# Compact attention, and grouped experts in one pass with gates spread by DMA and an fp32 second product

## The chip, the core and the metric

The kernel runs on one core of a Trainium2 chip. The metric is the device time of one execution, in microseconds. Each engine of the core has its own queue of instructions: PE (TensorE, matmuls; PEld is its weight load), DVE (VectorE), ACT (ScalarE), POOL (GpSimd), SP (SyncE, which issues most DMAs). Engines meet through semaphores: an instruction adds to one when it is done, a queue waits until one has reached a value. PE writes to PSUM; DVE and ACT read PSUM and SBUF, POOL and DMA only SBUF here.

## The reference

An audio tower of four layers on 2048 tokens (64 sequences of 32) of 128 channels. Every layer is `h = h + attn(norm(h)); h = h + ffn(norm(h))`; the attention-like part is another one in every layer (a two-way Mamba, a Mamba-2, softmax attention, a gated recurrence) and so is the feed-forward part (experts of four kinds). The two parts of this case are the experts of layer 0,

```python
w, idx = _gate(x2, gate_w, gate_b)            # 64 experts in 8 groups, 4 groups kept, 8 experts a token
# at most CAP = 256 tokens an expert, later ones dropped
h = jax.nn.silu(einsum('ecd,edm->ecm', xb, w1)) * einsum('ecd,edm->ecm', xb, w3)
yb = einsum('ecm,emd->ecd', h, w2)            # then weighted by w and summed over a token's 8 experts
```

and the attention of layer 2, with 8 heads of 16 channels, over sequences of 32 tokens:

```python
scores = einsum('bhtd,bhsd->bhts', Q, K) / scale
ctx = einsum('bhts,bhsd->bhtd', softmax(scores), V)
y = ctx_joined @ W_o.T + x                    # then a layer norm with gamma and beta
```

## The kernel before

The kernel is one program of stages, each a block in which all five engines have their own list; between blocks stands a barrier. `H` (128 tokens of a tile on the partitions, 16 tiles) is the residual stream; `normalise` writes it, normalised and turned, to `XT` (channels on the partitions, 2048 tokens).

**Experts of layer 0** (`m0r`, `m0x`, `m0a` in the rows). `route_grouped` (L797) computes the router's scores, picks 8 of 64 experts per token and makes a table of gates, `scores`, in which a zero stands where an expert is not taken or is full. `split_gates` (L273) then cuts each gate into three bf16 parts by six operations on DVE; eight groups of transposes (L870) and eight copies on ACT (L881) turn them to `gateT`. Meanwhile SP loads the first four units of weights and POOL splits them into a high and a low fp32r half (`Weights`, L336 and L340).

All experts then run on all tokens, and the gates, mostly zero, do the choice. A unit is two experts, 64 + 64 of their hidden channels on the 128 partitions; 32 units. `gated_experts` (L580) goes over two halves of the tokens, in each over two sections of 16 units, in each over turns of four units in a hardware loop; a unit has two steps of 512 tokens, so 128 steps. A step on PE is `first` (L680): a bf16 product that spreads the gates to the partitions through a selector (L689, to `pg`), three fp32r products to `pa` and three to `pb` (L310 to L312, high times high, low times high, high times low); and two steps behind it `second`: three fp32r products into `acc`. ACT does silu of `pa` (L739) and rounds the gated value to its high half (L745); DVE multiplies by `pb` (L773), by the gates `pg` (L781) and takes the low half (L786). At the end of a half ACT copies `acc` to `OT`; a further stage, `add_turned` (L155), turns it and adds it to `H` (L174).

The last layer's experts (`m3x`) use the same function with `quick=True`: there `second` is one plain fp32 product (L699) of the unsplit weights and `HF`. They are not touched.

**Attention of layer 2** (`t2x`). `attend` (L1166) first makes keys for all tokens (L1255) and values (L1261), then goes over 16 tiles of 128 tokens, four sequences in each. Per tile and for each of 8 heads it makes queries that are zero outside the head (L1267), scores of all 128 by 128 tokens (L1274), of which DVE copies the four diagonal 32x32 blocks (L1350), softmax on DVE and ACT (L1353 to L1367, back into a block-diagonal tile `PB`), eight transposes (L1280), eight context products (L1286), then one transpose (L1294) and the output product (L1298); DVE adds the input (L1373). The pieces of a tile are staggered over four turns of a hardware loop (`staggered`).

## Time and profile before

| | us |
|---|---|
| median of 3 runs (3541.46 to 3542.61) | 3541.78 |
| the profiled execution | 3536.09 |
| its span in the trace | 3534.3 |
| busy in the span: PE, DVE, ACT, POOL | 2676.8, 2605.6, 1452.0, 1345.2 |
| mean granted clock of PE | 0.884 |

The span is what the trace of the profiled execution covers. The granted clock is the share of PE's full speed (2.4 GHz) that the chip grants; 0.50 is 1.2 GHz. Matmuls overlap, so PE's busy time counts more than its time at work: what a product costs in a row of products is read from start to start.

### The profile page before, as it was taken

To read this page: it belongs to the slowest core of one execution; us is meant where nothing else is said; L and a number is where in the kernel's file an instruction comes from. 1 tells how busy PE (TensorE), PEld (TensorE's weight loads), DVE (VectorE), ACT (ScalarE), POOL (GpSimd) and SP (SyncE) were. 2 spreads that over 40 slices of the span, in tenths; PEclk is the share of its full clock that TensorE was granted. 3 is DMA by queue.
4 is the path that set the end of the run, shared out by engine and by line. 5 is a ranking of instruction groups with operands and counts; after the bars stand their busy time and mean duration, and the time that the engine had idled before them with its cause. 6 is when DMAs were issued, how large, how long until landed. Compare 5 with 4: busy or idle time off the path is not lost. (4 is left out here: it accounts for less than half of the span.)

```text
span 3534.3 us, 33370 instructions
## 1 busy us (share of the span) xinstructions
PE 2676.8 (76%) x9719; PEld 1618.9 (46%) x9719; DVE 2605.6 (74%) x3856; ACT 1452.0 (41%) x2279; POOL 1345.2 (38%) x864
## 2 busy tenths in 40 slices
PE   0677677667767837999479885699997779868499
PEld 0223233322323325666338464477776657523355
DVE  5599799579979967878375566588875658659477
ACT  0544444254354313444243432477763257420222
POOL 1199499439939922444216142100000010024132
PEclk9799799879979968999689898699998879879699
DMA  4055054034424301110000000000000000000011
GB/s 123 17 125 113 13 132 107 18 57 113 87 54 111 93 13 32 39 38 27 28 6 0 19 6 4 31 25 19 25 1 10 0 30 19 4 12 12 10 36 39
DMA packets 83027, 145.59 MB, mean 41 GB/s; under 512 B 11584, under 2 KB 29968, under 8 KB 82544
## 3 DMA queue, kind: packets, MB, share of 16 engines
q1 hardware_dynamic: 82384, 143.00, 16.5%
q0 software_dynamic: 512, 1.05, 0.1%
q8 instruction: 57, 0.93, 0.1%
q14 instruction: 74, 0.61, 0.1%
HBM read 141.92 MB, written 2.10 MB: 41 GB/s over the span
## 5 line engine op out<-in xcount | busy, mean ns | idle before, releaser
L546 DVE TENSOR_TENSOR m1x_HS<-m1x_R,m1x_HS 128x512 fp32r<-128x512 f32 x256 | 177.1, 692 | 91.4 <-ACT m1x_HS L512 85.3
L1010 POOL TENSOR_TENSOR g_H<-g_H,t2x_GB 128x2048 f32<-128x2048 f32 x1 | 4.5, 4497 | 575.1 <-SPq L978 575.1
L505 ACT ACTIVATE m1x_R<-m1x_ph,m1s_W 128x512 f32<-128x512 f32 x256 | 176.8, 690 | 102.5 <-PE m1x_ph L312 100.8
L1576 POOL TENSOR_TENSOR t3xs_QH<-t3xs_HS,t3xa_Q 128x1536 f32<-128x1536 f32 x16 | 62.1, 3879 | 365.0 <-DVE t3xs_HS L1562 365.0
L1928 PE MATMUL t0x1fs_acc<-t0x1fs_HC,g_ident 128*128 128x512 f32 x256 | 134.6, 658 | 37.9 <-POOL t0x1fs_HC L2009 37.8
L1928 PE MATMUL t0x0fs_acc<-t0x0fs_HC,g_ident 128*128 128x512 f32 x256 | 133.8, 653 | 38.6 <-POOL t0x0fs_HC L2009 38.4
L1928 PE MATMUL t0x1bs_acc<-t0x1bs_HC,g_ident 128*128 128x512 f32 x256 | 131.9, 646 | 36.5 <-POOL t0x1bs_HC L2009 36.4
L1928 PE MATMUL t0x0bs_acc<-t0x0bs_HC,g_ident 128*128 128x512 f32 x256 | 130.8, 641 | 37.5 <-POOL t0x0bs_HC L2009 37.4
L2009 POOL TENSOR_TENSOR t0x0fs_HC<-t0x0fs_HS,t0x0fs_CB 128x1024 f32<-128x1024 f32 x64 | 150.8, 2445 | 4.8 <-DMA t0x0fs_CB<-t0x0f_bc_rows 3.7
L2009 POOL TENSOR_TENSOR t0x0bs_HC<-t0x0bs_HS,t0x0bs_CB 128x1024 f32<-128x1024 f32 x64 | 149.1, 2360 | 8.8 <-DMA t0x0bs_CB<-t0x0b_bc_rows 3.8
L2009 POOL TENSOR_TENSOR t0x1bs_HC<-t0x1bs_HS,t0x1bs_CB 128x1024 f32<-128x1024 f32 x64 | 149.2, 2361 | 8.4 <-DMA t0x1bs_CB<-t0x1b_bc_rows 3.7
L2009 POOL TENSOR_TENSOR t0x1fs_HC<-t0x1fs_HS,t0x1fs_CB 128x1024 f32<-128x1024 f32 x64 | 148.7, 2351 | 4.9 <-DMA t0x1fs_CB<-t0x1f_bc_rows 3.6
L739 ACT ACTIVATE m0x_S<-m0x_pa 128x512 f32<-128x512 f32 x128 | 76.6, 598 | 176.5 <-PE m0x_pa L312 176.5
L336 POOL TENSOR_TENSOR m0s_WR<-m0s_W,m0s_ZERO 128x384 fp32r<-128x384 f32 x64 | 64.7, 1012 | 216.0 <-PE m0x_acc L312 215.8
L773 DVE TENSOR_TENSOR m0x_T<-m0x_S,m0x_pb 128x512 f32<-128x512 f32 x128 | 88.1, 688 | 58.8 <-PE m0x_pb L312 55.0
L546 DVE TENSOR_TENSOR m2x_HS<-m2x_R,m2x_HS 128x512 fp32r<-128x512 f32 x128 | 88.5, 692 | 56.0 <-ACT m2x_HS L512 53.0
L310 PE MATMUL m1x_ph<-m1s_XR,m1s_WR 128*128 128x512 f32 x256 | 114.0, 445 | 0.0
L505 ACT ACTIVATE m2x_R<-m2x_ph,m2s_W 128x512 f32<-128x512 f32 x128 | 88.3, 690 | 51.9 <-PE m2x_ph L312 51.1
L310 PE MATMUL m1x_py<-m1x_HS,m1s_WR 128*128 128x512 f32 x256 | 107.0, 418 | 1.8 <-DVE m1x_HS L546 1.0
L312 PE MATMUL m1x_ph<-m1s_XR,m1s_WR 128*128 128x512 f32 x256 | 102.2, 399 | 0.0
L311 PE MATMUL m1x_ph<-m1s_XR,m1s_WR 128*128 128x512 f32 x256 | 101.9, 398 | 0.0
L786 DVE TENSOR_TENSOR m0x_HS<-m0x_HF,m0x_HS 128x512 fp32r<-128x512 f32 x128 | 101.6, 795 | 0.1
(932 smaller groups left out, 8276.8 us busy)
## 6 DMA issues: line engine op xcount, KB each, us to landing
t0x0fs_CB<-t0x0f_bc_rows SPq DMA_DIRECT2D x32, 512.0 KB, 6.4
t0x0bs_CB<-t0x0b_bc_rows SPq DMA_DIRECT2D x32, 512.0 KB, 6.5
t0x1fs_CB<-t0x1f_bc_rows SPq DMA_DIRECT2D x32, 512.0 KB, 6.4
t0x1bs_CB<-t0x1b_bc_rows SPq DMA_DIRECT2D x32, 512.0 KB, 6.9
m0s_W<-in_L_units SPq DMA_DIRECT2D x64, 192.0 KB, 2.4
m1s_W<-in_L_w SPq DMA_DIRECT2D x16, 514.0 KB, 3.6
m3s_W<-in_L_units SPq DMA_DIRECT2D x32, 193.0 KB, 2.4
t0x0fs_BB<-t0x0f_bc_rows SPq DMA_DIRECT2D x21, 256.0 KB, 3.6
```

What stands on the lines that cost most here:

```text
L310: pe.matmul(out, lhsT[0], rhs[0], start=start, stop=False, skip_group_check=True)
L311: pe.matmul(out, lhsT[1], rhs[0], start=False, stop=False, skip_group_check=True)
L312: return pe.matmul(out, lhsT[0], rhs[1], start=False, stop=stop, skip_group_check=True)
L336: pool.tensor_tensor(self.WR[:, j, 0, :], self.W[:, j, 0:self.cut], self.ZERO[:, :], ALU.add).then_inc(self.rounded, 1)
L505: a.activation(R[:, s % 4, :], ph[s % 4][:, :], ACT.Relu, bias=W[:, e % RAW, weights.cut + c:weights.cut + c + 1]).then_inc(relu_ready, 1)
L546: v.tensor_tensor(HS[:, s % 4, 1, :], R[:, s % 4, :], HS[:, s % 4, 0, :].bitcast(F32), ALU.subtract).then_inc(low_made, 1)
L739: nc.scalar.activation(S[:, k % 2, :], pa[k % 2][:, :], ACT.Silu).then_inc(s_ready, 1)
L773: nc.vector.tensor_tensor(T2[:, k % 2, :], S[:, k % 2, :], pb[k % 2][:, :], ALU.mult).then_inc(t2_ready, 1)
L786: nc.vector.tensor_tensor(HS[:, k % 2, 1, :], HF[:, k % 2, :], HS[:, k % 2, 0, :].bitcast(F32), ALU.subtract).then_inc(low_made, 1)
L1576: nc.gpsimd.tensor_tensor(QH[:, j % 2, 0:SPLIT], HS[:, j % 2, 0:SPLIT], Q[:, 0:SPLIT], ALU.mult).then_inc(qh_pool, 1)
L1928: mm = pe.matmul(acc[:, dh, :], ident[:, :], HC[:, m % 3, dh, :], start=False, stop=False, skip_group_check=True)
L2009: nc.gpsimd.tensor_tensor(HC[:, m % 3, :, :], HS[:, m % 5, :, :], rows, ALU.mult).then_inc(hc_made, 1)
```

## The change

*Routing.* `split_gates` goes. `scores` itself is turned, four groups of 64 rows, and copied by ACT to `GT_rows` in fp32; SP stores each group to a DRAM table `gate_rows` (64 experts by 2048 tokens). The weights' split covers 256 columns in place of 384.

*Experts.* `grouped_experts` takes the place of `gated_experts` and `add_turned`: one pass of 32 units by four groups of 512 tokens, 128 steps written out. Before a unit SP loads the two experts' gate rows from DRAM, each spread to 64 partitions, to one of three buffers `GS`; the second product is one fp32 product; four accumulators hold all tokens; turning and adding to `H` stand at the end of the same block.

*Attention.* `attend` goes over eight pairs of tiles, written out. Keys and queries for all tokens come first. POOL spreads a pair's keys over eight heads with a mask (`KM`); a score product has the 32 queries of one sequence as weights and its 8 x 32 masked keys as moving operand, and writes a strip of 32 partitions, so that only wanted scores are made. Values are made per sequence, with the sequence's 32 tokens repeated four times (`XQ`, by ACT), and masked by DVE (`VB`); four transposes turn a pair's probabilities, and 16 context products of 64 weight columns by 32 write the context already turned (`pct`).

```diff
+def grouped_experts(nc, name, H, XR, ident, gate_rows, stored, weights):
...
+            def _(sp):
+                sp.wait_ge(stored, 16 * GROUPS)
+                for u in range(UNITS):
+                    if u >= GB:
+                        sp.wait_ge(gated, GROUPS * (u - GB + 1))
+                    for e in range(2):
+                        sp.dma_start(GS[64 * e:64 * (e + 1), u % GB, :],
+                                     gate_rows[2 * u + e, :].partition_broadcast(64)).then_inc(g_loaded[u % GB], 16)
+                    if u >= 1 and u + RAW - 1 < UNITS:
+                        sp.wait_ge(summed, GROUPS * u)
+                        weights.load(sp, u + RAW - 1, (u + RAW - 1) % RAW)
...
+                def first(s):
+                    u, g = place(s)
+                    j = u % RAW
+                    if g == 0:
+                        pe.wait_ge(w_split, RAW + u + 1)
+                    if s >= 2:
+                        pe.wait_ge(t_ready, s - 1)
+                    x = [XR[:, n, tokens(g)] for n in range(2)]
+                    product(pe, pa[s % 2][:, :], [WR[:, j, n, 0:P] for n in range(2)], x).then_inc(a_ready, 1)
+                    product(pe, pb[s % 2][:, :], [WR[:, j, n, P:2 * P] for n in range(2)], x).then_inc(b_ready, 1)
+                def second(s):
+                    u, g = place(s)
+                    pe.wait_ge(gated, s + 1)
+                    pe.matmul(acc[g][:, :], W[:, u % RAW, 2 * P:3 * P], HF[:, s % 3, :], start=(u == 0),
+                              stop=(u == UNITS - 1), skip_group_check=True).then_inc(summed, 1)
+                for s in range(STEPS + 2):
+                    if s < STEPS:
+                        first(s)
+                    if s >= 2:
+                        second(s - 2)
...
+                def bend(s):
...
+                    v.tensor_tensor(T2[:, s % 2, :], S[:, s % 2, :], pb[s % 2][:, :], ALU.mult).then_inc(t_ready, 1)
+                def gate(s):
...
+                    if g == 0:
+                        dve.wait_ge(g_loaded[u % GB], 32 * (u // GB + 1))
+                    if s >= 3:
+                        dve.wait_ge(summed, s - 2)
+                    v.tensor_tensor(HF[:, s % 3, :], T2[:, s % 2, :], GS[:, u % GB, tokens(g)], ALU.mult).then_inc(gated, 1)
+                for s in range(STEPS + 1):
+                    if s < STEPS:
+                        bend(s)
+                    if s:
+                        gate(s - 1)
...
@@ route_grouped
+                for g in range(GROUPS):
+                    sp.wait_ge(turned_read, g + 1)
+                    s = slice(g * GROUP, (g + 1) * GROUP)
+                    sp.dma_start(gate_rows[:, s], GT_rows[:, s]).then_inc(stored, 16)
...
-                split_gates(nc, link, blocks(scores), [gates[:, :, :, 32 * i:32 * i + 32] for i in range(3)],
-                            blocks(part16), blocks(work)).then_inc(gates_ready, 1)
+                v.tensor_tensor(flat(scores), flat(scores), flat(ahead), ALU.mult).then_inc(gates_ready, 1)
...
@@ attend
+            def _(pool):
+                pool.wait_ge(loaded, 128)
+                for i in range(PAIRS):
+                    if i % 2 == 0:
+                        pool.wait_ge(kq_read, i + 1)
+                    if i >= 2:
+                        pool.wait_ge(sc_made, i - 1)
+                    keys = KT[:, i * W:(i + 1) * W].unsqueeze(1).broadcast_to([P, NH, W])
+                    nc.gpsimd.tensor_tensor(KM[:, i % 2, :, :], keys, spread(HM[:, :], W), ALU.mult).then_inc(km_made, 1)
...
+                def values(i):
...
+                        pe.wait_ge(vb_made, i)
+                    pe.wait_ge(x_spread, i + 1)
+                    for s in range(8):
+                        mm = pe.matmul(pv[:, s // 4, s % 4 * P:(s % 4 + 1) * P],
+                                       XQ[:, i % 2, s, :, :].rearrange("p r l -> p (r l)"), WV[:, :], start=True, stop=True)
+                    mm.then_inc(v_made, 1)
+                def scores(i):
+                    pe.wait_ge(km_made, i + 1)
...
+                    for u in range(2):
+                        for q in range(QUADS):
+                            c = slice(u * P + q * L, u * P + (q + 1) * L)
+                            mm = pe.matmul(psc[i % 2][q * L:(q + 1) * L, u * NH:(u + 1) * NH, :],
+                                           QT[:, i * W + u * P + q * L:i * W + u * P + (q + 1) * L],
+                                           KM[:, i % 2, :, c], start=True, stop=True)
...
+                def context(i):
...
+                            for h in range(2):
+                                mm = pe.matmul(pct[h * 64:(h + 1) * 64, u * P + q * L:u * P + (q + 1) * L],
+                                               VB[:, i * 8 + u * 4 + q, h, :],
+                                               PT[:, i % 2, u * 2 + h, q * L:(q + 1) * L], start=True, stop=True)
...
+                staggered([(values, 0), (scores, 0), (turn_probs, 1), (output, 3), (context, 2)])
...
+                staggered([(spread_x, 0), (exps, 1), (turned_probs, 2), (turned_context, 3)])
...
+                staggered([(softmax_first, 0), (values, 0), (softmax_second, 0), (output, 3)])
```

The three last lines are the orders on PE, ACT and DVE; the number is the lag of a piece in pairs. On DVE `softmax_first` reduces and subtracts the maximum straight out of PSUM, `values` writes `VB`, `softmax_second` sums, inverts and multiplies.

## Rows read from the trace of the kernel before

**Rows 1.** Stretches: busy us (instructions) of engines, granted clock, DMA share, GB/s.

```profile
1352.00:1684.00 332.00, 315.88 (x1284) 215.06 (x1283) 267.09 (x384) 146.40 (x259) 140.34 (x120) 0.99 0.12 36
...
2681.00:2808.00 127.00, 115.04 (x944) 110.22 (x944) 81.69 (x208) 46.10 (x81) 0.00 (x0) 0.95 0.00 0
```

**Rows 2.** Order of time in m0x: start, length, engine, line; two gate products.

```profile
1500.46 0.39 PE L689 MATMUL m0x_pg<-m0s_gateT,g_sel 96*128 96x512 bf16 x1
...
1502.76 0.39 PE L689 MATMUL m0x_pg<-m0s_gateT,g_sel 96*128 96x512 bf16 x1
```

**Rows 3.** Order of time in m3x: second product in fp32, next product.

```profile
3404.31 1.02 PE L699 MATMUL m3x_acc<-m3x_HF,m3s_W 128*128 128x512 f32 x2
...
3405.17 0.38 PE L689 MATMUL m3x_pg<-m3s_gateT,g_sel 96*128 96x512 bf16 x1
```

**Rows 4.** View of a tile, DVE in m0x: ns min/median/max, first and last start.

```profile
L781 DVE TENSOR_TENSOR m0x_HF<-m0x_T,m0x_pg x128: 686/686/690, 1354.9 to 1680.2; 128x512 f32<-128x512 f32 x128
...
L786 DVE TENSOR_TENSOR m0x_HS<-m0x_HF,m0x_HS x128: 682/684/1493, 1357.1 to 1681.6; 128x512 fp32r<-128x512 f32 x128
```

**Rows 5.** Order of time, end of routing and start of m0x.

```profile
1339.11 0.69 DVE L275 CAST m0r_part<-m0r_scores 128x1024 bf16<-128x1024 f32 x1
...
1343.28 1.22 DVE L280 TENSOR_TENSOR m0r_gates<-m0r_work,m0r_part 128x1024 f32<-128x1024 f32 x1
...
1347.46 1.09 ACT L881 ACTIVATE m0s_gateT<-m0r_turned 96x512 bf16<-96x512 f32 x2 [0.33 <-PE m0r_turned L870]
...
1350.11 1.09 ACT L881 ACTIVATE m0s_gateT<-m0r_turned 96x512 bf16<-96x512 f32 x2 [0.23 <-PE m0r_turned L870]
...
1352.34 0.38 PE L689 MATMUL m0x_pg<-m0s_gateT,g_sel 96*128 96x512 bf16 x1
```

**Rows 6.** Order of time, end of m0x and m0a.

```profile
1678.96 0.39 PE L312 MATMUL m0x_pb<-m0s_XR,m0s_WR 128*128 128x512 f32 x1
...
1685.39 2.48 DVE L174 TENSOR_TENSOR g_H<-g_H,m0a_turned 128x512 f32<-128x512 f32 x4 [3.14 <-PE m0a_turned L166]
```

**Rows 7.** DMA issues: count, KB each, median us to landing; then landing of t0x0fs_CB.

```profile
m0s_W<-in_L_units SPq DMA_DIRECT2D x64, 192.0 KB, 2.4
...
t0x0f_bc_rows<-t0x0fp_BCF SPq DMA_DIRECT2D x1, 256.0 KB, 2.6
...
DMA to landing us min/median/max: 4.7/6.4/15.3
```

**Rows 8.** Stretch at the start of a scan (columns as in rows 1).

```profile
183.00:190.00 7.00, 6.52 (x13) 2.76 (x14) 4.81 (x4) 1.66 (x3) 6.82 (x4) 0.76 0.89 168
```

**Rows 9.** Order of time on PE, part of one tile in t2x.

```profile
2747.80 1.86 PE L1286 MATMUL t2x_pc<-t2x_V,t2x_PT 128*128 x16
2749.50 2.03 PE L1267 MATMUL t2x_pq<-g_XT,t2x_WQ 128*128 x16
2751.37 1.04 PE L1280 MATMUL t2x_ppt<-g_ident,t2x_PB 128*128 128x128 f32 x8
```

**Rows 10.** Order of time on PE in t1xft: eight passes of 256 columns.

```profile
1863.08 1.89 PE L2442 MATMUL t1xft_po<-t1xf_WO,t1xft_YT 128*128 128x256 f32 x8
1864.81 0.60 PE L2416 MATMUL t1xft_pyt<-g_ident,t1xft_YG 128*128 128x128 f32 x4
```

**Rows 11.** Order of time: first queries and last add of t2x.

```profile
2680.85 2.05 PE L1267 MATMUL t2x_pq<-g_XT,t2x_WQ 128*128 128x128 f32 x16 [0.69 <-ACT t2x_V L1311]
...
2807.55 0.29 DVE L1373 TENSOR_TENSOR t2x_Y<-t2x_po,t_XN 128x128 f32<-128x128 f32 x1 [4.94 <-PE t2x_po L1298]
```

**Rows 12.** View of a line, POOL: ns min/median/max of one.

```profile
L1576 POOL TENSOR_TENSOR t3xs_QH<-t3xs_HS,t3xa_Q x16: 3856/3881/3889, 3142.9 to 3268.8; 128x1536 f32<-128x1536 f32 x16
```

**Rows 13.** Key products of t2x (order of time); weight loads of t3xg (view of tile).

```profile
2670.33 6.11 PE L1255 MATMUL t2x_pq<-g_XT,t2x_WK 128*128 128x512 f32 x8 [6.71 <-DMA t2x_GB<-in_L_attn_ln_beta]
...
L1440 PEld LDWEIGHTS t3xg_pB<-g_XT,t3xg_W x8: 92/124/151, 3097.6 to 3101.9; 128*16 128x16 f32 x8
...
L1440 PEld LDWEIGHTS t3xg_pA<-t3xg_MID,t3xg_W x8: 181/332/332, 3104.9 to 3109.8; 16*128 16x128 f32 x8
```

More of the change, by code:

```diff
@@ L864, in _ @@
                 pe.wait_ge(gates_ready, 1)
[L865 to L868 removed]
+                for g in range(GROUPS):
+                    if g >= 2:
+                        pe.wait_ge(turned_read, g - 1)
                     for t in range(GT):
[L870 removed]
+                        mm = pe.transpose(turned[g % 2][0:E, t * P:(t + 1) * P], scores[:, g * GT + t, :], ident[:, :])
                     mm.then_inc(turned_ready, 1)
@@ L1263, in _ @@
[L1263 to L1274 removed]
+                pe.wait_ge(loaded, 128)
@@ new lines, in _ @@
+                for n in range(2 * GROUPS):
+                    if n >= 2:
+                        pe.wait_ge(kq_read, n - 1)
+                    g = n // 2
+                    pe.matmul(pv[:, n % 2, :], (WK, WQ)[n % 2][:, :], XT[:, g * GROUP:(g + 1) * GROUP],
+                              start=True, stop=True).then_inc(kq_made, 1)
+                def values(i):
+                    if i == 0:
+                        pe.wait_ge(kq_read, 2 * GROUPS)
+                    else:
+                        pe.wait_ge(vb_made, i)
[4 more added lines that the diff above has]
+                    mm.then_inc(v_made, 1)
@@ L1300, in _ @@
-                staggered(pe, [(queries, 0), (turn_probs, 2), (turn_context, 3), (scores, 0), (output, 3), (context, 2)])
+                    if i >= 1:
+                        pe.wait_ge(o_read, i)
+                    for u in range(2):
+                        mm = pe.matmul(po[:, u, :], CT[:, i % 2, u * P:(u + 1) * P], WO[:, :], start=True, stop=True)
+                    mm.then_inc(o_made, 1)
+                staggered([(values, 0), (scores, 0), (turn_probs, 1), (output, 3), (context, 2)])
```

347 lines of the change are left out of this document (186 added, 161 removed).

## The prediction

> **What bounds the kernel now.** Only two stages of the program are touched, so I first cut the span into stages with the table of stretches. The grouped-experts loop is 332 us long and PE is busy in 316 of it at a granted clock of 0.99; the attention loop is 127 us, PE busy 115, clock 0.95 [rows 1]. DVE (267 and 82) and the others have room. A busy PE is not a PE at its best, so I next read pitches, from start to start, in the order of time. In the expert loop a step without a stall goes from one gate product to the next in 2.30 us [rows 2]: ten products of 512 columns (one for the gates, six first, three second), 0.23 each. Over 128 steps that would be 294 us; the loop has 332, so 38 are stalls (the low half on DVE, which ends last before the second product, the restart of the loop, the change of halves). The rest of the kernel (about 3000 us) has the same code before and after, and stages stand one behind another with a barrier, so what a touched stage saves, the kernel saves.
>
> **Experts, the second product and the gates.** Removed on PE per step: the gate product and three second products, 4 x 0.23 = 0.92. Added: one fp32 product, which runs as two passes. The last expert stage has this very product: the pair starts at 3404.31 and the next product at 3405.17, 0.86 later [rows 3]. So a step is 6 x 0.23 + 0.86 = 2.24 against 2.30: PE's own work hardly shrinks. The gain is that the copy on ACT and the low half on DVE go, 0.68 us at the median and up to 1.49 [rows 4], and with them the chain that PE now waits for.
>
> Does anything else then bind? DVE has two products a step, about 0.69 each [rows 4], 1.4 of 2.24. The first needs PE's second group; DVE runs it, then the gate product of the step before, some 1.8 us after the first products end; PE wants that 2.24 after. So some 0.4 us of slack. The gate product now reads two SBUF tiles, as the removed low half did, whose longest was 1.49 [rows 4], and GpSimd still splits two pieces a unit, narrower ones. If each of 64 pieces held up a gate by 0.5 us beyond the slack once in five, it is 6 us; I take 0, keep 0 to 6, none of it a gain. The new wait on DVE for the gate rows has the next step's first product behind it, and PE behind that.
>
> The whole loop in one pass of 128 steps has no second opening, no change of halves, no loop restarts: 128 x 2.24 = 287.
>
> **Gate rows by DMA.** Each unit of four steps brings 1 MB of gate rows (each of two rows spread to 64 partitions) and 192 KB of weights, 1.25 MB in 4 x 2.24 = 8.96 us. Spread loads in the scan stage moved 168 GB/s with the DMA engines 0.89 busy [rows 8]; 192 KB land in 2.4 us [rows 7], of which I put 1.8 down as fixed (estimate from that row, at 0.6 for the bytes). So a unit's loads need 1.25 MB / 168 = 7.4 us, under 8.96. Their order matters more: SP's queue issues unit u+1's gate rows only behind its wait for the sums of unit u-1 and behind the weights of unit u+3. From that sum to the sum of the first step of unit u+1 there are five steps, 11.2 us, less the gate product, the second product and two hand-overs (0.69 + 0.86 + 0.2): 9.45 us for the rows to land. The estimate is 0.2 + 1.8 + 7.4 = 9.4. It just fits, so I take no stall; this is the thinnest margin of the sum. If the landing takes D, the stall is (D - 9.45) / 2 a unit (it counts in two of the five steps), 32 times.
>
> **Routing, start and end.** The six operations that split the gates go: from 1339.11 to 1344.50 [rows 5], 5.4 us. Of eight groups turned, four are left: their copies ended at 1348.55, so in future at 1343.1. New: four stores to DRAM on SP behind the copies, then SP's wait for them with all gate rows queued behind it. The last store, issued near 1343.2, lands 2.6 later as a like store did [rows 7]; the first megabyte 1.8 + 6.2 after that, at 1353.8. PE starts as before 1.1 us behind the last copy (1351.20 to 1352.34 [rows 5]) plus 0.4 for the store, does three steps' first products and waits; the first sum ends at 1355.5. The 125 sums behind it: 1635.5. The last step then needs two gate products, its sum, a copy, four turns and an add, about 5 us: 1640.5. Now: the last first product starts at 1678.96 and the adds end at 1687.87 [rows 6]. **Experts: 47 us saved.**
>
> **Attention.** Now a tile of 128 tokens takes 127 / 16 = 7.9 us. The change does a pair of tiles at a time: per pair, on PE:
> - values: 8 products of 128 columns, two passes each, 16 passes; sixteen such passes take 2749.50 to 2751.37 [rows 9]: 1.87.
> - scores: 8 products of 32 weights columns by 256, 16 passes. Eight passes of 256 take 1.73 [rows 10], 0.216 each: 3.46.
> - turns: 4, of eight in 1.04 [rows 9]: 0.52. Output: four passes at 0.117: 0.46.
> - context: 16 products, 32 passes of 64 weight columns by 32. Sixteen passes with 128 weight columns and 16 moving take 1.70 [rows 9], which is the weight load: 32 x 0.106 = 3.40 at most. A load of 16 columns took 124 ns at the median where 128 in the same step took 332 [rows 13], so width counts; at half, 1.70. No row has 64 columns; I take the middle, 2.55.
>
> Sum 8.9 us a pair (8.0 to 9.7). The output now lands in strips of 32 and 64 partitions, which no row of before does; a change of strip width could cost a product's latency beyond its pitch, 0.39 - 0.23 = 0.16 [rows 2], four times a pair: 0 to 0.64, I take 0 and keep 0.64 x 8 = 5 us. The Trainium skill (TensorEngine Tiling (Array Packing), Key Properties) speaks against this change here: changing the tiling mode drains the TensorE; it gives no price, and no row of before shows it.
>
> Others per pair: DVE reduces and subtracts 128x512 out of PSUM, masks 128x1024 values, sums, inverts, multiplies, adds: four at 0.69, one at 1.22 [rows 4, 5], 0.6 (estimate) for the rest, 4.6 and some hand-overs, under 8.9. GpSimd spreads the masked keys, 128x2048: 5.2 at 3.88 / 1536 a column [rows 12], double buffered, under 8.9 even at 1.5 times that. ACT has four copies, off the path. PE's new waits (for the keys, for the masked values) have the turns and contexts of older pairs behind them, so a late GpSimd would hold up all.
>
> Fill: four key products took 6.11 us at the slow clock [rows 13]; now there are eight before the loop, the values' products go into it, and the copy that spreads x stands behind eight other copies on ACT: first values near 2683 instead of the first queries at 2680.85 [rows 11]. In the first three pairs PE waits for DVE's masked values (0.69 + 0.69 + 1.22 + 0.3 = 2.9 behind the scores): scores end at 2688.3, 2696.6, 2704.8. Five more pairs at 8.9: 2749.3. Drain (estimate from the same prices): DVE 4.5 for the last softmax, turn and copy 1.5, two contexts 5.1, two outputs with their copies and the last add 2.6, 13.7 in all: 2763. Now the last add ends at 2807.84 [rows 11]. **Attention: 45 us saved** (bounds: 8.0 a pair and a short drain 51; 9.7, drains and GpSimd in the way 33).
>
> **The sum.** 47 + 45 = 92. The profiled execution took 3536.09 (span 3534.3 and 1.8 around it): 3444. The median of the runs lies 5.7 above it, 3541.78: 3450.
>
> **Rivals.**
> 1. *Strips overlap on PE.* Score products of one pair go to four different strips of PSUM, contexts to two. If a pass to one strip runs beside a pass to another while two passes to the same strip follow one another, 16 passes take 9 slots: 9 x 0.216 = 1.94, and the contexts 17 x 0.106 = 1.8. A pair is then 6.6, fill and drain are 6 shorter, the attention saves 61: 3434. For it: only that the outputs are disjoint; against: no row shows two products at once. The Trainium skill says that they do run at once (TensorE: Matmul & The Clock Gate, Part 3): three column strips measured 2.38 times as fast; by that figure scores would be an estimated 1.45 a pair.
> 2. *Gate rows come late.* At 140 GB/s D is 2.0 + 8.9 = 10.9, the stall 0.73 a unit, 23 us: 3473. For it: the margin of 0.05 us, and that half a megabyte of spread rows took 6.4 at the median [rows 7], by itself (6.4 - 1.8) 114 GB/s, which would make 57 us and 3507. Against: those landings hold time behind other loads of their queue, and the rows are now four times as long.
> 3. *Slower than before.* The same queue, but a landing so late that all gains go: 92 / 32 = 2.9 us a unit, D = 15.2, 84 GB/s. A half-megabyte load did once take 15.3 [rows 7]; if that were the rule for a megabyte, D near 20 would give 32 x 5.3 = 169 us: 3619. Against: it is the longest of its stage, over twice the median.
> 4. *The product is no cheaper.* If GpSimd's splits and DVE's two-SBUF gate keep stalling PE as the low half does now, steps stay at 2.4 and the experts save 27: 3470. That is the change not doing what it says for its larger half.
>
> **Chances.** Forecast 0.50 (own range 3438 to 3462), strips overlap 0.21, late rows 0.18, product no cheaper 0.07, slower 0.03, unnamed 0.01. The range 3428 to 3480 takes in the first two, most of the third, and the bounds of context, drains and slack. A measurement tells about 0.2%, 7 us, from no change: faster 0.95, same 0.02, slower 0.03.
>
> **What would show it.** In the profile after: products of the second kind in pairs 0.86 apart and steps of 2.24 in the expert loop, no PE wait for the gate product at a unit's first step (if there is one, rival 2, and the DMA landing says by how much); expert stage ends near 1640, attention loop near 85 us; score passes 0.216 apart (rival 1 if several start within one). The prediction is wrong if a pair is paced by GpSimd or DVE, or if PE's clock falls in the new waits.

## The result: 3428.57 us, 3.2% faster, and the profile after

The changed kernel takes 3428.57 us at the median of its four runs (3421.51 to 3432.15); the ratio to the kernel before is 0.9676, with a 95% interval of 0.9658 to 0.9694. The forecast was 3450, the range began at 3428: the time lies 21 us below the forecast, at the range's low end; taken by the ratio, 0.9676 of 3541.78, it is 3427.0, a microsecond below the range. The profiled execution took 3425.36 us, its span is 3423.6.

The first question is which stage the difference comes from. The start of each stage's first statistics on VectorE (DVE) marks the border. From the layer norm ahead of the experts to the one ahead of the next scan, 408.9 us (1280.0 to 1688.9) became 363.7 (1281.6 to 1645.3): **45.2 saved, 47 forecast**. From the norm ahead of the attention to the start of the next stage, 169.0 (2654.1 to 2823.1) became 103.0 (2611.3 to 2714.3): **66.0 saved, 45 forecast**. All else together moved by half a microsecond. So the experts came out within 2 us of their sum, and the miss is in the attention.

The view of stretches of the kernel after, over the expert loop and the attention loop (columns as in [rows 1]: us, then busy us and instructions of PE, PEld, DVE, ACT, POOL, granted clock, DMA share, GB/s):

```profile
1346.00:1641.00 295.00, 290.96 (x1024) 194.57 (x1025) 165.13 (x256) 79.36 (x132) 44.02 (x56) 0.99 0.58 133
2639.00:2699.00 60.00, 47.77 (x576) 38.24 (x576) 35.73 (x56) 19.38 (x33) 21.63 (x6) 0.87 0.00 1
```

Against [rows 1] the expert loop is shorter and as full as it was: PE 290.96 of 295 us, at a granted clock of 0.99. The attention loop went from 127 us to 60, and is no longer full: PE 47.77 of 60, clock 0.87 on average where it was 0.95. In it PE has become so quick that it waits.

**One pair of the attention.** Order of time on PE in the kernel after (start, length, engine, line, operation, count, and in brackets the idle time ahead of it with its releaser):

```profile
2676.73 2.05 PE L1393 MATMUL t2x_pv<-t2x_WV,t2x_XQ 128*128 128x128 f32 x16 [0.58 <-DVE t2x_VB L1485]
2678.71 1.07 PE L1404 MATMUL t2x_psc<-t2x_KM,t2x_QT 128*32 128x256 f32 x16
2679.71 0.66 PE L1414 MATMUL t2x_ppt<-g_ident,t2x_PB 128*128 128x128 f32 x4
2680.20 0.61 PE L1436 MATMUL t2x_po<-t2x_WO,t2x_CT 128*128 128x128 f32 x4
2680.74 1.12 PE L1426 MATMUL t2x_pct<-t2x_PT,t2x_VB 128*64 128x32 f32 x32
2682.45 2.05 PE L1393 MATMUL t2x_pv<-t2x_WV,t2x_XQ 128*128 128x128 f32 x16 [0.58 <-DVE t2x_VB L1485]
```

Read it by starts. The 16 score passes go from 2678.71 to 2679.71: 1.00 us, where the prediction had 3.46. The 32 context passes are busy for 1.12 (1.05 from start to start, in runs below where the values follow at once), where it had 2.55. Turns 0.49 and output 0.54 are about as priced, values 1.98 against 1.87. From values to values the pair takes 5.72 us (forecast 8.9), and PE needs only some 5.1 of it; ahead of the values it waits for DVE's masked values (VB). DVE in the same pair:

```profile
2679.85 0.69 DVE L1491 TENSOR_REDUCE t2x_mx<-t2x_psc 128x16 f32<-128x512 f32 x1 [1.19 <-PE t2x_psc L1404]
2680.57 0.69 DVE L1495 TENSOR_TENSOR t2x_SC<-t2x_psc,t2x_mx 128x512 f32<-128x512 f32 x1
2681.18 1.21 DVE L1485 TENSOR_TENSOR t2x_VB<-t2x_pv,t2x_LM 128x1024 f32<-128x1024 f32 x1
```

DVE does the maximum of the scores, the subtraction and the mask in this order. This is a ring of two engines, each waiting for the other once a pair: PE's values (1.98) and scores (1.00), then DVE's maximum, subtraction and mask (2680.57 - 2679.85, 0.61 and 1.27 to PE's next start: 2.60), and 0.14 to hand over: 5.72. The mask doesn't need the scores; it stands behind them only because DVE's order puts it there, and PE's next values need the PSUM tile that it reads. Ahead of the second, third and fourth pairs' values this wait was longer, 2.75, 2.08 and 1.03 us. Behind the first two of them PE's clock fell: the view of stretches has it at 0.50 (1.2 GHz) from 2647 to 2649 and from 2653 to 2656, and a score group took up to 1.87 us instead of 1.00. The second and third pairs took 7.3 us each. The second pair on PE:

```profile
2644.94 2.77 PE L1393 MATMUL t2x_pv<-t2x_WV,t2x_XQ 128*128 128x128 f32 x16 [2.75 <-DVE t2x_VB L1485]
2647.64 1.94 PE L1404 MATMUL t2x_psc<-t2x_KM,t2x_QT 128*32 128x256 f32 x16
2649.51 0.66 PE L1414 MATMUL t2x_ppt<-g_ident,t2x_PB 128*128 128x128 f32 x4
```

**The experts.** View of the tile of gated values (HF) on PE, then on DVE, each with ns min/median/max, first and last start, and then idle time (us, times) by releaser; after them the order of time around one step on PE:

```profile
L870 PE MATMUL m0x_acc<-m0x_HF,m0s_W x256: 590/591/959, 1355.2 to 1640.7; 128*128 128x512 f32 x128
its engine sat idle before it (us, times) until:
  DVE m0x_HF L914: 4.0, 2
```

```profile
L914 DVE TENSOR_TENSOR m0x_HF<-m0x_T,m0x_GS x128: 682/684/693, 1354.5 to 1639.2; 128x512 f32<-128x512 f32 x128
its engine sat idle before it (us, times) until:
  DMA m0x_GS<-m_gate_rows: 3.3, 1
```

```profile
1502.96 1.02 PE L870 MATMUL m0x_acc<-m0x_HF,m0s_W 128*128 128x512 f32 x2
1503.42 0.80 PE L310 MATMUL m0x_pa<-m0s_XR,m0s_WR 128*128 128x512 f32 x1
1504.05 0.40 PE L311 MATMUL m0x_pa<-m0s_XR,m0s_WR 128*128 128x512 f32 x1
...
1505.20 1.02 PE L870 MATMUL m0x_acc<-m0x_HF,m0s_W 128*128 128x512 f32 x2
```

A step goes from 1502.96 to 1505.20, 2.24 us as summed. The first sum runs from 1355.22 to 1356.71, where the forecast had it end at 1355.5; in this trace the stage begins 1.6 us later than before. PE waits for the gated values 4.0 us in the whole loop, DVE waits once for gate rows, 3.3 us at the very start, and the gate product never takes more than 0.693 us: neither late gate rows (rival 2) nor a stretched gate (rival 4) is to be seen. The missing 1.8 us are nearly all at the start: behind its first wait of 3.46 us PE's granted clock is 0.58 (1355.2 to 1359.0), and the second sum starts 3.85 us behind the first and not 2.24.

### The profile page after: what moved, and what is told of

Its sections match the earlier page's. It is cut to its first block and busy times, and to the rows that moved or that the text cites. A ratio compares the mean times of both kernels' runs of the same rounds, so it can differ in the third digit from the quotient of the medians.

```text
span 3423.6 us, 30207 instructions
## 1 busy us (share of the span) xinstructions
PE 2585.7 (76%) x9051; PEld 1524.3 (45%) x9051; DVE 2452.8 (72%) x3568; ACT 1357.1 (40%) x2101; POOL 1274.6 (37%) x808
## 3 DMA queue, kind: packets, MB, share of 16 engines
q8 instruction: 62, 1.02, 0.1%
q0 software_dynamic: 512, 1.05, 0.1%
## 5 line engine op out<-in xcount | busy, mean ns | idle before, releaser
L1374 POOL TENSOR_TENSOR t2x_KM<-t2x_KT,t2x_HM 128x2048 f32<-128x2048 f32 x8 | 28.8, 3605 | 458.4 <-ACT t2x_KT L1447 440.2
L870 PE MATMUL m0x_acc<-m0x_HF,m0s_W 128*128 128x512 f32 x256 | 131.3, 594 | 4.0 <-DVE m0x_HF L914 4.0
L336 POOL TENSOR_TENSOR m0s_WR<-m0s_W,m0s_ZERO 128x256 fp32r<-128x256 f32 x32 | 26.6, 830 | 259.7 <-DMA m0s_W<-in_L_units 259.6
L310 PE MATMUL m1x_ph<-m1s_XR,m1s_WR 128*128 128x512 f32 x256 | 114.0, 445 | 0.0
L310 PE MATMUL m0x_pa<-m0s_XR,m0s_WR 128*128 128x512 f32 x128 | 102.1, 797 | 1.8 <-PEq L966 1.8
L312 PE MATMUL m1x_ph<-m1s_XR,m1s_WR 128*128 128x512 f32 x256 | 102.1, 399 | 0.0
```

The costliest lines, as they stand in the source:

```text
L310: pe.matmul(out, lhsT[0], rhs[0], start=start, stop=False, skip_group_check=True)
L312: return pe.matmul(out, lhsT[0], rhs[1], start=False, stop=stop, skip_group_check=True)
L336: pool.tensor_tensor(self.WR[:, j, 0, :], self.W[:, j, 0:self.cut], self.ZERO[:, :], ALU.add).then_inc(self.rounded, 1)
L870: pe.matmul(acc[g][:, :], W[:, u % RAW, 2 * P:3 * P], HF[:, s % 3, :], start=(u == 0), stop=(u == UNITS - 1), skip_group_check=True).then_ ...
L1374: nc.gpsimd.tensor_tensor(KM[:, i % 2, :, :], keys, spread(HM[:, :], W), ALU.mult).then_inc(km_made, 1)
```

## Experiments

**The two halves alone.** `attention_alone` is the kernel before with the new attention, `experts_alone` with the new expert stage.

> The new attention stage alone; the expert stage stays as it was. By the traces of before and after, the time from the start of the layer norm ahead of it to that behind it fell from 169.0 to 103.0 us. If the gain belongs to that stage alone, this kernel takes 3542 - 66 = 3476 us, with 8 pairs at 5.7 us in steady state. If part of the 66 us comes from what the new expert stage leaves behind (state of the clock, of the queues), it lies nearer to 3542 - 45 = 3497 us. The whole change's runs lay 10 us apart where those of before lay 2 apart: if the attention is what varies, this kernel's runs do too.

> The new expert stage alone; the attention stays as it was. The stage's stretch fell from 408.9 to 363.7 us in the traces: 3542 - 45 = 3497 us if the two parts are independent. If it is this part whose runs vary (gate rows that come from DRAM while the products run), its runs lie some 10 us apart.

Measured: 3474.66 us, ratio 0.9818 (0.9793 to 0.9843), and 3489.42 us, ratio 0.9860 (0.9835 to 0.9885), where the kernel before took 3537.8 on that chip: 63 and 48 us, 111.5 together, where the whole change has 113.6. Layer norm to layer norm, the attention took 88.0 us alone and 87.8 in the whole change (before: 154.1); the expert stage took 364.6 alone and 363.7 in the whole change. Within the spread of the runs the two parts add up, and the 66 us belong to the attention's code. The expectations about the spread of the runs are void: on this chip the kernel before spread from 3530.77 to 3545.22 itself, and in the trace of `attention_alone` the untouched expert stage takes 413.3 us where it had 408.9, so the old code varies too.

**Is it the strips?** In `one_strip` the products stay as narrow as they are, but share a strip (and the PSUM tiles are set to zero once ahead of the loop):

```diff
-  psc[i % 2][q * L:(q + 1) * L, u * NH:(u + 1) * NH, :],
+  psc[i % 2][0:L, u * NH:(u + 1) * NH, :],
...
-  pct[h * 64:(h + 1) * 64, u * P + q * L:u * P + (q + 1) * L],
+  pct[0:64, u * P + q * L:u * P + (q + 1) * L],
```

> The changed kernel, with all score products of a pair written to the first 32 partitions, and all context products to the first 64; the weights stay as narrow as they were (32 and 64 columns). The score rows of three of four sequences and the upper heads' contexts are left out by this, and the PSUM tiles are set to zero once ahead. If products to different strips run at once on TensorE, and that is the extra gain: the 16 score passes take 16 x 0.216 = 3.46 us again and not 1.00, the 32 context passes 2.5 and not 1.0, and a pair becomes bound by TensorE at 1.87 + 3.46 + 0.52 + 0.46 + 2.55 = 8.9 us: 8 pairs give about 20 to 25 us more than the changed kernel, some 3450 us. If narrow weights alone make a product cheap: no change, 3428 us.

In `wide_scores` the score products are 128 weight columns wide and write all 128 partitions:

```diff
-  mm = pe.matmul(psc[i % 2][q * L:(q + 1) * L, u * NH:(u + 1) * NH, :],
-                 QT[:, i * W + u * P + q * L:i * W + u * P + (q + 1) * L],
+  mm = pe.matmul(psc[i % 2][:, u * NH:(u + 1) * NH, :],
+                 QT[:, i * W + u * P:i * W + (u + 1) * P],
```

> The changed kernel, with score products whose weights are all 128 queries of a unit and whose result goes to all 128 partitions; each one overwrites the one before, so that the scores of three of four sequences are left out. Contexts stay as they are. If strips overlap: the score passes take 3.46 us, and the ring values, scores, maximum, subtraction, mask becomes 1.87 + 3.46 + 2.6 + 0.3 = 8.2 us a pair, 8 pairs some 15 to 20 us more, about 3446 us. If narrow weights alone are what is cheap, the same 3446 us; then the kernel with one strip does not slow down. If neither matters and a pass of 256 columns simply is cheaper here than elsewhere, no change: 3428 us.

Measured: 3447.09 us (0.9742, 0.9709 to 0.9775) and 3442.43 us (0.9729, 0.9696 to 0.9762); attention norm to norm 106.8 and 104.5 us against 87.8. Order of time on PE, first `one_strip`, then `wide_scores`:

```profile
2683.25 2.05 PE L1394 MATMUL t2x_pv<-t2x_WV,t2x_XQ 128*128 128x128 f32 x16
2685.23 3.64 PE L1407 MATMUL t2x_psc<-t2x_KM,t2x_QT 128*32 128x256 f32 x16
2688.80 0.66 PE L1417 MATMUL t2x_ppt<-g_ident,t2x_PB 128*128 128x128 f32 x4
2689.30 0.61 PE L1439 MATMUL t2x_po<-t2x_WO,t2x_CT 128*128 128x128 f32 x4
2689.84 2.05 PE L1429 MATMUL t2x_pct<-t2x_PT,t2x_VB 128*64 128x32 f32 x32
2691.82 2.05 PE L1394 MATMUL t2x_pv<-t2x_WV,t2x_XQ 128*128 128x128 f32 x16
```

```profile
2685.13 2.05 PE L1393 MATMUL t2x_pv<-t2x_WV,t2x_XQ 128*128 128x128 f32 x16 [0.70 <-DVE t2x_VB L1485]
2687.02 3.62 PE L1404 MATMUL t2x_psc<-t2x_KM,t2x_QT 128*128 128x256 f32 x16
2690.48 0.60 PE L1414 MATMUL t2x_ppt<-g_ident,t2x_PB 128*128 128x128 f32 x4
...
2693.28 2.05 PE L1393 MATMUL t2x_pv<-t2x_WV,t2x_XQ 128*128 128x128 f32 x16 [0.70 <-DVE t2x_VB L1485]
```

With one strip the scores take 3.57 us again and the contexts 1.98, PE has no wait left, and the pair is 8.57: nearly the forecast's 8.9. In the loop nothing but the place of the output was changed, so running beside one another in different strips is the cause; narrow weights alone give nothing (3.57 with 32 columns, 3.46 with 128). One rival is left by this edit: the products now also overwrite one another's output. It doesn't fit the other runs: in `strip_by_strip` below, contexts that go one half at a time to columns of their own still take 1.78 us from start to start, and the score passes, of which four go to each strip to outputs of their own, take 1.00 us as a group, no less than 4 x 0.216 = 0.86. With wide scores the ring paces the pair, 8.15 us, 8.2 expected. Four strips made the scores 3.6 times as fast, two halves the contexts 1.9 times (1.98 to 1.05).

**Does the order of the products matter?** `strip_by_strip` does both score products of a strip behind each other, and all lower contexts ahead of all upper ones; `runs_of_four` does the contexts in fours:

```diff
# strip_by_strip, scores
-  for u in range(2):
-      for q in range(QUADS):
+  for q in range(QUADS):
+      for u in range(2):
# strip_by_strip, contexts
-  for u in range(2):
-      for q in range(QUADS):
-          for h in range(2):
+  for h in range(2):
+      for u in range(2):
+          for q in range(QUADS):
# runs_of_four, contexts (inside "for u in range(2):")
-  for q in range(QUADS):
-      for h in range(2):
+  for h in range(2):
+      for q in range(QUADS):
```

> The changed kernel with the same products in another order: both score products of a strip behind each other, then the next strip; all context products of the lower half, then all of the upper. If what counts is that neighbours in TensorE's queue go to different strips, each strip's second product waits for its first, and only the ends of strips overlap: 5 products' time of 0.43 us, some 2.2 us for the scores and 2.0 for the contexts; TensorE then needs 1.87 + 2.2 + 0.52 + 0.46 + 2.0 = 7.05 us a pair against 5.7, some 11 us more, about 3438 us. If the engine takes products for free strips out of their order, no change: 3428 us.

> The changed kernel with the context products in runs of four to a half of the output: four to the lower 64 partitions, four to the upper, and so on. In turns they took 1.00 us, with 16 and 16 they took 1.77, all to one half 1.98. If TensorE looks only some four passes ahead, each change of half saves about 0.21 us: 3 changes, 1.98 - 0.63 = 1.35 us. If it looks eight passes ahead or more, 1.0 to 1.1 us as in turns; if only neighbours overlap, about 1.8. The time of the whole stays within 2 us of the changed kernel's, since the ring sets the pair.

Measured: 3434.49 us (0.9693, 0.9674 to 0.9712) and 3428.63 (a single run); attention norm to norm 91.5 and 88.9 us against 87.8. On PE, one pair of `strip_by_strip` and one group of contexts of `runs_of_four`:

```profile
2678.14 2.05 PE L1393 MATMUL t2x_pv<-t2x_WV,t2x_XQ 128*128 128x128 f32 x16
2680.12 1.09 PE L1404 MATMUL t2x_psc<-t2x_KM,t2x_QT 128*32 128x256 f32 x16
2681.14 0.66 PE L1414 MATMUL t2x_ppt<-g_ident,t2x_PB 128*128 128x128 f32 x4
2681.63 0.61 PE L1436 MATMUL t2x_po<-t2x_WO,t2x_CT 128*128 128x128 f32 x4
2682.17 1.85 PE L1426 MATMUL t2x_pct<-t2x_PT,t2x_VB 128*64 128x32 f32 x32
```

```profile
2672.89 1.43 PE L1426 MATMUL t2x_pct<-t2x_PT,t2x_VB 128*64 128x32 f32 x32
```

Both theories expected of `strip_by_strip` fail on one half each. The scores are as quick as in turns (1.02), though four passes of a strip stand behind each other; the contexts are not (busy 1.85, in turns 1.12, in one strip 2.05). Both fit if some four passes can stand queued for one strip while the next strip's go on: a strip's four score passes then hide the next strip's, but of 32 context passes only the last few of the lower half overlap, 2.05 - 1.85 = 0.2 us, three to four passes of 0.062. By that, three changes of half should leave 2.05 - 3 x 0.21 = 1.42 busy, and `runs_of_four` shows 1.43. The 1.43 was not known when the depth was read from 1.85, which speaks for it; but that it is a queue of this depth is argued from these numbers, and no row shows it directly.

**Is the ring what paces the pair now?** `values_ahead` moves the values one pair ahead on all engines, `dve_values_first` only changes DVE's order:

```diff
# values_ahead: PE, ACT, DVE
-  staggered([(values, 0), (scores, 0), (turn_probs, 1), (output, 3), (context, 2)])
+  staggered([(scores, 2), (values, 1), (turn_probs, 3), (output, 5), (context, 4)])
...
-  staggered([(spread_x, 0), (exps, 1), (turned_probs, 2), (turned_context, 3)])
+  staggered([(spread_x, 0), (exps, 2), (turned_probs, 3), (turned_context, 4)])
...
-  staggered([(softmax_first, 0), (values, 0), (softmax_second, 0), (output, 3)])
+  staggered([(softmax_first, 2), (values, 1), (softmax_second, 2), (output, 5)])
# dve_values_first: DVE
-  staggered([(softmax_first, 0), (values, 0), (softmax_second, 0), (output, 3)])
+  staggered([(values, 0), (softmax_first, 0), (softmax_second, 0), (output, 3)])
```

> The changed kernel with the value products one pair ahead of the scores on all engines: TensorE does scores of a pair, then values of the next; VectorE reduces and subtracts, then masks the next pair's values while ScalarE takes the exponentials. If a pair is paced by the ring values, scores, maximum, subtraction, mask (1.87 + 1.00 + 0.69 + 0.69 + 1.21 and handing over, 5.72), this opens it: TensorE's own 4.85 us or VectorE's 4.6 with a short wait set the pair, about 5.0 us, and the first pairs, which wait 1 to 2.7 us for the mask at a low clock, gain more: 6 to 11 us less than the changed kernel, 3418 to 3422 us. If something else paces the pair (GpSimd's masked keys, 3.6 us, or ScalarE), no change, 3428 us; the one more step of the pipeline could even cost 3 us.

> The changed kernel with one change: VectorE masks a pair's values ahead of the maximum of its scores, and not behind the subtraction. The ring is opened by that too, but the mask no longer fills VectorE's wait for the exponentials (0.75 us): VectorE then needs 1.21 + 0.69 + 0.69 + 0.75 + 0.68 + 0.25 + 0.73 + 0.41 = 5.4 us a pair against 5.72. So 2 to 3 us less than the changed kernel, 3425 us; if the ring is not the pace, no change.

Measured: 3424.11 us (0.9664, 0.9648 to 0.9680) and 3421.63 us (0.9655, 0.9638 to 0.9671). Their intervals overlap with the changed kernel's, so the stage has to tell: norm to norm 83.3 and 81.0 us, against 87.8. On PE, two pairs' starts of `values_ahead`, then of `dve_values_first`:

```profile
2677.52 1.07 PE L1404 MATMUL t2x_psc<-t2x_KM,t2x_QT 128*32 128x256 f32 x16
...
2682.44 1.07 PE L1404 MATMUL t2x_psc<-t2x_KM,t2x_QT 128*32 128x256 f32 x16
```

```profile
2672.02 2.05 PE L1393 MATMUL t2x_pv<-t2x_WV,t2x_XQ 128*128 128x128 f32 x16
...
2677.09 2.05 PE L1393 MATMUL t2x_pv<-t2x_WV,t2x_XQ 128*128 128x128 f32 x16
```

In steady state a pair is 4.92 us with the values ahead, and some 5.08 with DVE's order changed, both below 5.72 and without a wait on PE: the ring was the pace. The deeper pipeline gains less in all, since its first pairs wait for the probabilities (PE 2.14, 1.53 and 2.34 us in the first of them). For the simple change of order the expected 2 to 3 us came out as 6.8: a pair is 5.08 and not 5.4, and the first pairs lost their long waits too, which that estimate had left out.

**How much room have the gate rows?** `gates_twice` loads each unit's rows twice, the second time to buffers that nothing reads, and lets DVE wait for both:

```diff
-      sp.dma_start(GS[64 * e:64 * (e + 1), u % GB, :],
+      for again in range(2):
+          sp.dma_start(GS[64 * e:64 * (e + 1), again * GB + u % GB, :],
...
-  dve.wait_ge(g_loaded[u % GB], 32 * (u // GB + 1))
+  dve.wait_ge(g_loaded[u % GB], 64 * (u // GB + 1))
```

> The changed kernel, with every unit's gate rows loaded twice, the second time to tiles that nothing reads: 2 MB and 192 KB a unit. If the spread rows come at 168 GB/s at most, as the prediction took from the scan stage, a unit takes 13.7 us and not 9.0, 32 units 150 us more, 3578 us, and by the prediction's margin formula (D = 15.4) at least 32 x 3.0 = 96 us more. If DMA moves rows of this length much faster (over 250 GB/s), the products still hide them: 3428 us.

Measured, in a single run: 3514.75 us, 86 us over the changed kernel; the expert stage took 451.7 us and not 363.7. In stretches (columns as above), the middle of the loop with doubled rows, then of the changed kernel:

```profile
1450.00:1500.00 50.00, 43.04 (x141) 28.11 (x140) 22.65 (x35) 10.76 (x18) 6.74 (x8) 0.93 0.93 197
```

```profile
1450.00:1500.00 50.00, 50.00 (x180) 33.58 (x179) 28.93 (x45) 13.16 (x22) 8.03 (x10) 1.00 0.59 135
```

DMA moves some 195 GB/s over the loop with its engines 0.91 to 0.93 busy, and DVE waits 80.0 us for gate rows in 26 places. Doubled, 2.29 MB a unit at that rate are 11.75 us, 2.8 over the 8.98 of four steps; 32 units make 89 us, and the stage grew by 88. So the loop asks for about 138 GB/s, where 195 were had. Both expectations missed: the first had the right mechanism and too low a rate (168, from [rows 8], a stretch of 7 us with other loads and shorter rows; why it was slower is not shown), and the margin formula of the prediction (32 x 3.0 = 96) came near by chance, since it rests on the same rate.

**Is a step PE's alone?** `one_pass_second` makes the second product one pass of rounded operands; GpSimd then splits 384 columns of weights and not 256:

```diff
-  HF = st.sb("HF", [P, 3, GROUP])
+  HF = st.sb("HF", [P, 3, GROUP], F32R)
...
-  pe.matmul(acc[g][:, :], W[:, u % RAW, 2 * P:3 * P], HF[:, s % 3, :], start=(u == 0),
+  pe.matmul(acc[g][:, :], WR[:, u % RAW, 0, 2 * P:3 * P], HF[:, s % 3, :], start=(u == 0),
...
-  weights = Weights(nc, s, ins["L0_units"], 4, 2 * P, 0)
+  weights = Weights(nc, s, ins["L0_units"], 4, 3 * P, 0)
```

> The changed kernel, with the second product of the experts as one product of rounded operands in place of the fp32 one; the low part of both operands is left out. If a step is paced by TensorE's products alone, 6 x 0.23 + 0.86 = 2.24 us, it becomes 7 x 0.23 = 1.61 us, 128 x 0.63 = 80 us less than the changed kernel: 3348 us; the gate rows then come at 1.24 MB in 6.44 us, 193 GB/s, which is what the run with doubled rows moved at most (195), so a wait for them may take back 10 to 20 us. If VectorE's or GpSimd's work or the hand-overs pace the step, it stays above 2.1 us and the time above 3405 us.

Measured: 3380.66 us (0.9540, 0.9523 to 0.9558), 48 us less than the changed kernel and not 80: a unit takes 7.5 us, a step 1.87 and not 1.61. Order of time where it goes, on DVE, GpSimd (POOL) and PE of that run, and then at the same place, on DVE and GpSimd, in the changed kernel:

```profile
1504.11 1.01 POOL L340 TENSOR_TENSOR m0s_WR<-m0s_W,m0s_WR 128x384 fp32r<-128x384 f32 x1
1504.12 1.54 DVE L914 TENSOR_TENSOR m0x_HF<-m0x_T,m0x_GS 128x512 fp32r<-128x512 f32 x1
...
1505.71 0.50 PE L870 MATMUL m0x_acc<-m0x_HF,m0s_WR 128*128 128x512 f32 x1 [0.69 <-DVE m0x_HF L914]
```

```profile
1501.56 0.68 DVE L914 TENSOR_TENSOR m0x_HF<-m0x_T,m0x_GS 128x512 f32<-128x512 f32 x1
...
1502.07 0.78 POOL L336 TENSOR_TENSOR m0s_WR<-m0s_W,m0s_ZERO 128x256 fp32r<-128x256 f32 x1 [7.40 <-DMA m0s_W<-in_L_units]
...
1502.93 0.73 POOL L340 TENSOR_TENSOR m0s_WR<-m0s_W,m0s_WR 128x256 fp32r<-128x256 f32 x1
...
1503.82 0.68 DVE L914 TENSOR_TENSOR m0x_HF<-m0x_T,m0x_GS 128x512 f32<-128x512 f32 x1
```

With one pass PE no longer hides DVE, and a gate product that starts with a split on GpSimd takes 1.54 us, while PE waits.

In both runs the two engines take turns, and whichever starts second bears the wait. Each of the 26 gate products of `one_pass_second` that starts well inside a split (between 1362 and 1590) ends 0.54 to 0.57 us behind that split. In the changed kernel the first split starts inside a gate product in 26 of the 28 units looked at, and there it is the split that grows, from 0.72 us to between 0.74 and 1.08, while the gate product keeps its 0.68 to 0.69. Weights land at nearly the same place of every unit, and a later split costs nothing there. That is why rival 4 didn't show. The Trainium skill (GPSIMD Engine Reference, 1. Specifications) says that GpSimd contends with VectorE instructions that read two SBUF inputs; the trace agrees: the first product of the step, which reads one operand from PSUM, stays between 686 and 691 ns in that run, the gate product, with two from SBUF, goes from 683 to 1540.

**The better version, and the rest of the question.** `best` takes DVE's order from above, lets PE wait for the key and query weights alone, and spreads the first two pairs of x ahead of the copies on ACT; `changed_again` is the changed kernel beside it on the same chip:

```diff
-  for tile, src in ((WK, wk), (WQ, wq), (WV, wv), (WO, wo), (HM, head_mask), (LM, lane_mask)):
+  for tile, src in ((WK, wk), (WQ, wq)):
+      sp.dma_start(tile[:, :], src).then_inc(kq_loaded, 16)
+  for tile, src in ((HM, head_mask), (WV, wv), (WO, wo), (LM, lane_mask)):
...
-  pe.wait_ge(loaded, 128)
+  pe.wait_ge(kq_loaded, 32)
...
+  spread_x(0, True)
+  spread_x(1, True)
   for n in range(2 * GROUPS):
```

> The changed kernel once more, as the measure for the next one on the same chip: 0.9676 of the kernel before, as measured, between 0.966 and 0.969.

> Three edits to the changed kernel's attention stage. VectorE masks a pair's values ahead of its softmax (in the run with that edit alone, first statistics to first statistics took 81.0 us and not 87.8). TensorE waits for the key and query weights alone and not for the six loads behind them (now 7.1 us of waiting, of which the last six issues of 0.47 us are some 3). ScalarE spreads the first two pairs of x ahead of the eight copies of keys and queries, while it waits anyway (TensorE now waits 1.7 us for it). Together 6.8 + 3 + 1.7 = 11 us less than the changed kernel, a ratio lower by 0.003: 0.9643 of the kernel before. If the waits only move (the copies of keys and queries behind the spreads, the mask behind the loads), 7 us less: 0.9656.

Measured: 3429.22 us, 0.9676 (0.9661 to 0.9690), and 3416.87 us, 0.9640 (0.9627 to 0.9653): the intervals don't meet. Of the three edits only DVE's order was also run by itself. Norm to norm the attention takes 74.2 us against 88.0. PE's wait for weights fell from 7.11 to 3.19 us, the idle time ahead of its first values from 1.72 to 0.73, and the clock granted over the loop is 0.97 where it was 0.87:

```profile
2639.00:2690.00 51.00, 43.20 (x576) 35.16 (x576) 35.78 (x58) 18.70 (x33) 22.78 (x8) 0.97 0.01 1
```

`best_one_pass` joins it with the single second product, and GpSimd forms the low part of 256 columns and not of 384:

```diff
-  pool.tensor_tensor(self.WR[:, j, 1, :], self.W[:, j, 0:self.cut], self.WR[:, j, 0, :].bitcast(F32),
+  pool.tensor_tensor(self.WR[:, j, 1, 0:self.low], self.W[:, j, 0:self.low], self.WR[:, j, 0, 0:self.low].bitcast(F32),
```

> The three edits of the better attention stage together with the single second product of rounded operands (the low part of both operands is left out), and GpSimd forms the low part of the weights for 256 columns again and not for 384, since the third 128 are not used. The two gains add up: 3429 - 12 - 48 = 3369 us. In the run before, a step took 1.87 us where TensorE needs 1.61; VectorE's gate product took 1.35 and 1.54 us where GpSimd split weights beside it, and 0.69 elsewhere. If GpSimd's work is what stretches them, 0.2 to 0.3 us less of it a unit gives up to 0.2 us x 32 = 6 us more, 3363 us; if the stretch has another cause, the steps stay at 1.87.

Measured: 3360.41 us, 0.9482 (0.9467 to 0.9498), the fastest of all. On GpSimd and DVE:

```profile
1504.05 0.75 POOL L341 TENSOR_TENSOR m0s_WR<-m0s_W,m0s_WR 128x256 fp32r<-128x256 f32 x1
1504.14 1.20 DVE L915 TENSOR_TENSOR m0x_HF<-m0x_T,m0x_GS 128x512 fp32r<-128x512 f32 x1
```

The mean gate product between 1400 and 1550 us fell from 862 to 777 ns with the shorter split, and the expert stage from 312.9 to 308.3 us: the stretch follows GpSimd's work. A gate beside a split of 0.75 us took 1.20, where beside one of 1.01 it took 1.54; both end 0.54 us behind their split. Some 0.2 us of a step above 1.61 remain, with 10.7 us of waits for gate rows in 13 places among them.

## Why the prediction was wrong, and where it was right

- **Scores and contexts (the failing terms).** The attention's sum priced score passes one behind another, 16 x 0.216 = 3.46, and contexts at 2.55. In different strips they take 1.00 and 1.05. For passes in one strip the price of the scores was good (3.57 in `one_strip`), and that of the contexts too high: 1.98, 0.062 a pass, not far above its lower bound of 1.70. From the first values to the last scores the forecast had 66.3 us, and the loop took 46.3: these 20 us are nearly all of the miss. The last one is the fill: the first values start 27.9 us behind the first statistics, where the forecast had 28.9.
- **Rival 1 named the mechanism, and sized it too small.** It let only neighbours overlap, 9 slots for 16 passes, and gave 6.6 us a pair and 3434. In fact all four strips run at once (1.00 us is 4.6 slots), and for the scores the order doesn't matter (1.00 and 1.02). For the contexts 17 slots was right, at 0.062 each and not 0.106. On PE alone a pair would have come to 4.9 (4.92 in `values_ahead`); the ring with DVE then kept it at 5.72, so the size was wrong twice, in opposite directions, and that its 3434 lies within 6 us of the time is in part luck. The argument against it, that no row showed two products at once, was an absence: before had products into 16, 96 and 104 partitions, but none into different strips. The figure cited there from the Trainium skill (TensorE: Matmul & The Clock Gate, Part 3), three column strips 2.38 times as fast, agrees with the trace (four strips 3.6 times). A chance of 0.21 was too little for it.
- **The price of changing strips** (0 to 5 us, taken at 0) came out small: in `one_strip`, where the parts follow without a wait and strips, halves and the full width alternate, values, scores, turns and output are each within 0.12 us of their price (values 1.98 for 1.87, scores 3.57 for 3.46, output 0.54 for 0.46).
- **The wait for the mask** was foreseen behind the first three pairs (2.9 us from the end of the scores; idle times of 2.75, 2.08 and 1.03 measured), but not as the pace of all of them, since at 8.9 us PE would have covered it. Both of the prediction's own signs of being wrong came true: "a pair is paced by GpSimd or DVE", and PE's clock fell in the new waits (0.87 over the loop).
- **Drain**: 13.7 forecast, 13.3 measured from the last scores to the last add, though at a granted clock of 0.57 from 2689 to 2699 (context groups of 1.92 us).
- **GpSimd's masked keys** were put at 5.2 us and take 3.6, off the path either way.
- **Experts**: step 2.24 as summed, end of the first sum within 0.4 us when counted from the stage's start, saving 45.2 for 47. The lower clock behind the first wait, 1.6 us, was not in the sum. The fp32 product cost 0.86 as in [rows 3], including the next product's start.
- **Gate rows**: no stall, as forecast, but called "the thinnest margin" wrongly. With 195 GB/s instead of 168 a unit's loads need 6.4 us and not 7.4; an engine share of 0.89 in [rows 8] was taken for the limit.
- **Rival 4** did not show, by the phase of the splits and not for lack of a collision: GpSimd bore the wait. The 0 us taken for it was luck in this sense.
- **Two slips of arithmetic** change nothing above: by its own terms (5 pairs shorter by 2.27, 6 us of fill and drain) rival 1 saves 62 us and gives 3433, and rival 3's D of 15.2 means 95 GB/s and not 84.

## What to carry to other kernels

Products that write disjoint strips of 32 partitions can be priced by the busiest strip rather than by their count, where products for different strips come in turns; where a change makes outputs narrow, look for this even if no row of before has it. Whoever prices one engine's work at a third must then ask what is late next: here a ring through another engine's order, opened by moving one instruction ahead of two others. A stall that is not seen may be missing only because the engine that has time to spare bears it; make the loop shorter and it may come back on the other one.

## What the runs showed of the hardware

- Score products of 32 weight columns into four strips ran 3.6 times as fast as into one (1.00 against 3.57 us for 16 passes of 256 columns), contexts of 64 columns into two halves 1.9 times as fast (1.05 against 1.98 for 32 passes). Narrow weights alone made no score pass cheaper.
- Sixteen contexts in turns took 1.12 us busy, in runs of four 1.43, one half after the other 1.85, in one strip 2.05: each change of half overlaps by about 0.2 us, three to four passes of 0.062. That passes for one strip can stand that deep in a queue while another strip goes on is argued, not shown.
- Rows spread to 64 partitions each came, with 8 KB a row and the weights' loads between, at 192 to 197 GB/s, the DMA engines 0.91 to 0.93 busy (`gates_twice`).
- A DVE product of 128x512 with two operands in SBUF and a GpSimd split ran in turns: a gate product that started inside a split ended 0.54 to 0.57 us behind it (up to 1.54 us long and not 0.68), a split that started inside a gate product grew from 0.72 to as much as 1.08 us and the gate product did not.
- A GpSimd product of 128x2048 with a broadcast operand took 3.60 us, less than one of 128x1536 in [rows 12].
